# Second cross-attention of 32 heads: the sum of exponentials moved into the next step of VectorE, the output addition moved to the end of the step

**Profiler page.** One profiled execution on the slowest core, in us unless ns is written; L12 is line 12 of the kernel. 1 busy time (PEld: TensorE's weight loads), 2 busy tenths in 40 slices (PEclk: granted clock), 3 DMA queues, 4 the chain that ended last, 5 costly groups with the idle time before them and its releaser, 6 DMA issues. The chain is left out here.

```text
span 2640.7 us, 42869 instructions
## 1 busy us (share of the span) xinstructions
PE 2313.2 (88%) x16316; PEld 1263.7 (48%) x16496; DVE 1856.0 (70%) x3032; ACT 1300.5 (49%) x2526; POOL 1093.2 (41%) x900
## 2 busy tenths in 40 slices
PE   2899999999999999688878886758889887899998
PEld 1565555555555655345444443324444444334444
DVE  6576767767677766567657875828888884887765
ACT  3344444444444444345433343646767764456665
POOL 2233332323332321123335432555565554466665
PEclk9999999999999999799888998879999998899999
DMA  4110101010101000200010001010000000210000
GB/s 167 41 41 1 41 2 41 1 41 2 41 1 41 1 33 1 67 17 25 9 62 9 5 1 30 1 39 25 17 17 25 17 13 1 85 61 17 17 17 17
DMA packets 25713, 72.01 MB, mean 27 GB/s; under 512 B 3170, under 2 KB 12002, under 8 KB 23324
## 3 DMA queue, kind: packets, MB, share of 16 engines
q1 hardware_dynamic: 25500, 69.14, 7.4%
HBM read 63.89 MB, written 4.19 MB: 26 GB/s over the span
## 5 line engine op out<-in xcount | busy, mean ns | idle before, releaser
L524 PE MATMUL a_ring<-a_w,a_ot 128*128 128x512 bf16 x1504 | 336.9, 381 | 2.0 <-issue 0.3
L450 PE MATMUL a_ring<-x_high,a_w 128*128 128x512 bf16 x961 | 296.8, 380 | 1.6
L3134 PE MATMUL f_ring<-f_xt,f_wgu 128*128 128x512 bf16 x877 | 229.3, 381 | 3.3 <-ACT f_part L3207 0.7
L3297 DVE SCALAR_TENSOR_TENSOR f_part<-f_ring,f_s_cols,f_part 128x512 f32<-128x512 f32 x224 | 167.9, 749 | 89.8 <-ACT f_part L3207 86.7
L524 PEld LDWEIGHTS a_ring<-a_w,a_ot 128*128 128x128 bf16 x1536 | 146.0, 98 | 174.8 <-issue 9.5
L392 POOL TENSOR_TENSOR a_q_r<-a_q_se,a_minus_half 128x16 f32<-128x16 f32 x32 | 92.8, 2900 | 328.6 <-DVE a_q_se L706 328.6
L3207 ACT ACTIVATE f_part<-f_ring,f_s_cols 128x512 f32<-128x512 f32 x224 | 153.2, 685 | 118.1 <-PE f_ring L3134 118.0
L3071 POOL TENSOR_TENSOR f_part<-f_part 128x512 f32<-128x512 f32 x112 | 159.4, 1424 | 118.3 <-DVE f_part L3297 118.3
L450 PE MATMUL a_ring<-x_low,a_w 128*128 128x512 bf16 x512 | 194.3, 380 | 1.8 <-issue 0.2
L434 PE MATMUL a_ring<-a_w,ctx_high 128*128 128x256 bf16 x1024 | 171.9, 275 | 25.0 <-DVE a_w L743 21.8
L581 ACT ACTIVATE a_sc<-a_sc 128x1024 f32<-128x1024 f32 x32 | 33.8, 1057 | 314.5 <-DVE a_sc L651 314.5
(11 more groups left out here) (378 smaller groups left out, 5507.0 us busy)
## 6 DMA issues: line engine op xcount, KB each, us to landing
staged<-in_w SPq DMA_DIRECT2D x8, 2560.0 KB, 23.1
staged<-in_f_w SPq DMA_DIRECT2D x14, 768.0 KB, 4.2
x_res<-in_x SPq DMA_DIRECT2D x4, 1024.0 KB, 10.1
ctx_f<-in_ctxT SPq DMA_DIRECT2D x4, 1024.0 KB, 14.7
e_c_f<-in_ctx SPq DMA_DIRECT2D x8, 512.0 KB, 3.5
last_rows_f<-in_ctx SPq DMA_DIRECT2D x16, 256.0 KB, 3.0
last_ct<-in_ctxT SPq DMA_DIRECT2D x16, 256.0 KB, 2.8
out_x<-x_res SPq DMA_DIRECT2D x16, 256.0 KB, 2.0
```

The lines of the kernel that those rows point to most:

```text
L450: last = nc.tensor.matmul(out[:], wg[a][:, cols:cols + HD0], env.xt[b][:, c, (k % NS) * W:(k % NS + 1) * W], start=(c == 0 and i == 0), st ...
L524: last = nc.tensor.matmul(out[:], ot[a][:, h, t * P:(t + 1) * P], wg[b][:, WO0 + h * D:WO0 + (h + 1) * D], start=(h == 0 and i == 0), stop ...
L3134: last = nc.tensor.matmul(bank(key)[:], wgu[:, c, i, k * P:(k + 1) * P], xt[p][:, n % 2, k, :], start=(p == 0), stop=(p == 1))
L3297: nc.vector.scalar_tensor_tensor(acc, bank(key)[:], s_cols[:, s % C3, i, k:k + 1], acc, ALU.mult, ALU.add).then_inc(dve_out, 1)
```

**Starting point.**

| quantity | value |
|---|---|
| time, median of 3 runs | 2641.6 us |
| the profiled execution's own time | 2642.5 us |
| its span | 2640.7 us |
| TensorE busy | 2313.2 us (88%) |
| VectorE busy | 1856.0 us (70%) |
| ScalarE busy | 1300.5 us (49%) |
| GpSimd busy | 1093.2 us (41%) |
| mean granted TensorE clock, share of full | 0.957 |
| subtraction of the maxima (L2034), first and last start | 1382.5 and 1606.3 us |

**Reference program.**

```python
def _L2_xattn_ref(query, key, value, Wq, bq, Wk, bk, Wv, bv, Wo, bo):
    Q = query @ Wq + bq
    K = key @ Wk + bk
    V = value @ Wv + bv
    Q = Q.reshape(B, S, NUM_KV, GROUPS, HEAD_DIM).transpose(0, 2, 3, 1, 4)
    K = K.reshape(B, S, NUM_KV, HEAD_DIM).transpose(0, 2, 1, 3)
    V = V.reshape(B, S, NUM_KV, HEAD_DIM).transpose(0, 2, 1, 3)
    scores = jnp.einsum('bhgqd,bhkd->bhgqk', Q, K) * scale
    w = jax.nn.softmax(scores, axis=-1)
    y = jnp.einsum('bhgqk,bhkd->bhgqd', w, V)
    y = y.transpose(0, 3, 1, 2, 4).reshape(B, S, EMBED)
    return y @ Wo + bo
```

**Modification.** Three pieces of work change their place in the order of their engine. On VectorE the sum and the reciprocal of sequence `s - 1` now stand in step `s`, directly behind `shift(s)`, where the sum of sequence `s` stood behind the evictions of step `s`; the sum waits in addition until the reciprocal before it is done. The addition of an output tile moves from the middle of the step to behind the normalization of a tile. On GpSimd the power that gives the layernorm's factor moves in front of the multiplication by the reciprocals. No operation is added or taken away.

```diff
@@ -1771,6 +1771,8 @@
                 n, i = s // NB2 + 1, s % NB2
                 if s + 3 < B:
                     block_keys(s + 3)
+                for t in turns.get(s + 2, ()):
+                    norm(t)
                 normalize(s)
                 if s == 0:
                     block_values(0)
@@ -1779,8 +1781,6 @@
                     out_weights_low(2 * s - 1)
                 if n < NS and i == 4:
                     block_values(n)
-                for t in turns.get(s + 2, ()):
-                    norm(t)
                 if s >= 8 and s % 4 == 0:
                     quant.factors(pool, s // 2 - 3)
             for t in range(B // 2 - 3, NT, 2):
@@ -2034,6 +2034,8 @@
                 nc.vector.tensor_tensor(flat(sc[:, b % 3]), flat(s_ps[:]), wide(mx), ALU.subtract).then_inc(shifted, 1)
 
             def total(b):
+                if b:
+                    dve.wait_ge(rden_ready, b)
                 dve.wait_ge(ex_done, b + 1)
                 nc.vector.tensor_reduce(den[:], flat(sc[:, b % 3]), AX.X, ALU.add).then_inc(den_done, 1)
                 dve.wait_ge(den_done, b + 1)
@@ -2083,18 +2085,18 @@
             for s in range(STEPS2):
                 if s < B:
                     shift(s)
+                if 1 <= s <= B:
+                    total(s - 1)
                 for t in turns.get(s - 1, ()):
                     turned_low(t)
                 if project.get(s - 1, "-")[0] == "v":
                     values_out(project[s - 1])
-                if s - 1 in out_tile:
-                    add_out(out_tile[s - 1])
                 if s % 2 == 0 and 4 <= s < B + 4:
                     heads_low((s - 4) // 2)
                 for t in turns.get(s + 1, ()):
                     normalized(t)
-                if s < B:
-                    total(s)
+                if s - 1 in out_tile:
+                    add_out(out_tile[s - 1])
                 for t in turns.get(s + 2, ()):
                     moments(t)
                 if s - 1 in out_tile:
```

**After the run.** Change in run time: -0.75%.

The changed kernel takes 2623.81 us (median of four runs, 2619.57 to 2625.38); the kernel before, run beside it, takes 2641.91 us (2641.15 to 2644.24). The ratio is 0.9925, with a 95% interval of 0.9912 to 0.9937: 18.1 us less.

What follows compares the result with a forecast made beforehand. TensorE bounds steps with query projections; elsewhere neither engine is full and VectorE's waits delay TensorE. About 13 us at the end and about 10 us in the blocks gave 2641.6 - 22.6 = 2619 us, range 2608 to 2635.

Steps and rivals of the forecast that it cites:

- stretches with query projections are bound by TensorE at full clock: Steps with a query projection: TensorE busy 15.79 of 16 us at full clock, so VectorE's order can win nothing there.
- About 13 us at the end of the stage: Last four or five pairs of steps: about 3 us won in each, 13 us.
- not all of VectorE's waits come back: From 1400 to 1600 us: VectorE's waits of 39.3 us return only in part, as TensorE's work becomes the bound.
- the 39.3 us of waits that the prediction counted: VectorE's waits in 200 us of the stage: 28.5 us for exponentials and 10.8 us for outputs.
- About 10 us in the blocks: The three blocks before the last pairs of steps: about 10 us won.
- The way to the other side that was named: Heads' low halves behind the sum delay TensorE's mix: sixteen even steps lose 1.5 us each, 2666 us; slower: chance 0.05.
- The 22.7 us that TensorE waited for the subtraction: TensorE's waits for VectorE's subtraction in 200 us of the stage, taken as what is to be had, 22.7 us.
- the quotients would still be ready in time: The quotient is ready some 4 us later but wanted only two steps on, so it should fit.

**Why the prediction was right in direction and place, and where it was too high.**

The prediction was 2619 us, 22.6 us less than before; 2623.8 us were measured, 18.1 us less. The main cause of the outcome is that VectorE no longer waits for the exponentials of its own step. Before, the sum of exponentials stood in the same step as the subtraction that makes them. On ScalarE the exponentials stand behind a copy that waits for TensorE's transposes, which come after the output projection. In a pair of steps without projections VectorE therefore waited 1.47 us for the output, 2.12 us for the exponentials, and 0.52 us for exponentials in the other step, 4.11 us of 14.16 us; 14.16 - 4.11 = 10.05 us, and 10.13 us were measured. With the new order in the last eight steps alone the kernel took 2629.2 us against 2642.1 us; with the old order put back in those steps alone it took 2635.3 us. With VectorE left as it was and only the exponentials moved in front of the copy on ScalarE it took 2624.1 us: the same wait, removed in another place, gave the same time, though with 12.0 us in the blocks and only 2.5 us at the end of the stage. There the output projection took 4.53 us at a granted clock of 0.60 instead of 2.54 us at 1.00, and VectorE waited 3.30 us for it. So it is in part chance that the two times agree so closely.

The Trainium skill, "Perfetto Trace Analysis", section "Optimization Strategy", advises to find the gaps on the engine within the stretch of interest, to see what it waits for there, and to make that start sooner or end faster. This trace agrees: VectorE's busy share over the whole span, 70%, named no cause, while its waits within the stage did, 28.5 us for exponentials between 1400 and 1600 us. In the changed kernel the exponentials were not made to start sooner; their reader was moved a step later.

Point by point:

- That stretches with query projections are bound by TensorE at full clock held in the main: from 1464 to 1480 us TensorE was busy 15.79 of 16 us before and after. The three pairs of steps wholly within query projections took 42.2 us before and 40.9 us after, not quite the nothing that was forecast. The gain in the blocks came from steps 8 to 12 and 16 to 20, which hold the steps without projections: 64.3 us before, 57.5 us after.
- About 13 us at the end of the stage was forecast. From step 22 to step 31 the trace shows 15.2 us less, and the two kernels that differ in the order of the last eight steps alone, from the changed kernel and from the one before, put 11.5 and 12.9 us there.
- The claim that not all of VectorE's waits come back, because TensorE's work becomes the bound, failed at the end of the stage. VectorE became the bound there, 9.82 of 10.13 us busy, with TensorE at 8.22 us, and all 4.11 us of VectorE's waits in a pair but 0.1 us came back. Over the whole stage it held: of the 39.3 us of waits that the prediction counted, the stage won 21.8 us.
- About 10 us in the blocks was the term that was too high: the trace shows 6.6 us. Two things took from it. In the first pair of steps GpSimd's masking of the values stands behind the multiplication by the reciprocals, which now waits for the later sum, and VectorE waited 3.85 us for it where it had waited 0.45 us; that pair of steps took 15.75 instead of 13.88 us. And the low halves of the heads stand behind the later sum, so that TensorE waited up to 2.75 us for them, most in a pair with an eviction of values, where the granted clock was 0.78 (0.80 before).
- The way to the other side that was named, the mix on TensorE waiting for the heads, was thus real but smaller than the gain. With the heads' low halves in front of the sum and the first masking in front of the multiplication, the kernel took 2612.5 us, 11.3 us less than the changed one. Of its 7.3 us within the stage, 3.5 us lie in the first pair of steps, which has no low halves of heads, and so come from the masking; the other 3.8 us are left to the heads.
- The 22.7 us that TensorE waited for the subtraction between 1400 and 1600 us were taken as the whole gain. 6.0 us of them stayed, and TensorE's wait for the heads' low halves rose from 1.9 to 9.1 us. That the sum for the stage came out near the 21.8 us that the trace shows is in part luck: the term for the end was 2.2 us too low and the term for the blocks 3.4 us too high.
- The prediction said that the quotients would still be ready in time, though the sum that they need comes later. That held: TensorE's transposes waited 0.6 us for them between 1400 and 1600 us.

The rest of the difference lies outside the stage. It won 21.8 us in the trace, but the first subtraction came 2.3 us later than before: the stage ahead, with the same instructions, took 3.0 us longer at a lower granted clock, 0.91 instead of 0.93. The two profiled spans differ by 20.1 us, the medians of all runs by 18.1 us. The other two pieces of the change are not the cause. The addition of outputs, moved alone behind a sum that stays in its own step, made the kernel slower, 2649.5 us; the sum then waited 40.6 us for exponentials instead of 28.5 us, and TensorE 29.6 us for the subtraction instead of 22.7 us. With GpSimd's power put back behind the multiplication alone the kernel took 2627.2 us, some 3 us more, not clear of the runs' spread.

**What to carry to other kernels.**

On an engine that works in order, look at what stands behind a wait, not only at its length: a reader of another engine's late result belongs one step later if its own reader has the time. Then look at what the moved work now stands in front of: here the heads and the first values paid for it, and the kernel with both put first took 11.3 us less. Where two waits follow each other in one loop, the second can take back what the first gave: with the exponentials moved on ScalarE instead, the wait for the output at the end of the stage grew from 1.47 to 3.30 us, as the projection ran at a lower clock.

**What the runs showed of the hardware that was not expected.**

In the stage ahead of the changed one TensorE idles 2.00 us before 48 small matmuls. The timeline of TensorE there, of the kernel before and then of the changed kernel:

```profile
1203.79 0.38 PE L1032 MATMUL e_ring<-ident,e_mid 128*128 128x128 f32 x2
1206.17 1.07 PE L1066 MATMUL e_ring<-e_w,e_xt_a 128*64 128x64 bf16 x48 [2.00 <-DVE e_xt_a L1430]
1207.50 0.39 PE L1053 MATMUL e_ring<-e_up,e_mid_t 64*128 64x512 bf16 x1 [0.26 <-issue]
```

```profile
1204.40 0.38 PE L1032 MATMUL e_ring<-ident,e_mid 128*128 128x128 f32 x2
1206.78 1.48 PE L1066 MATMUL e_ring<-e_w,e_xt_a 128*64 128x64 bf16 x48 [2.00 <-DVE e_xt_a L1430]
1208.73 0.60 PE L1053 MATMUL e_ring<-e_up,e_mid_t 64*128 64x512 bf16 x1 [0.47 <-issue]
```

The work and the idle time are the same, yet behind it the clock was full (2.4 GHz; granted 1.00) in one kernel and at its lower level (1.2 GHz; granted 0.52) in the other: 1.07 against 1.48 us, 0.39 against 0.60 us. The next group of these matmuls started 22.5 us later before and 25.5 us later in the changed kernel. From their first to their last start these matmuls (L1066) took 163.7 us before and 166.7 us in the changed kernel. The Trainium skill, "TensorE: Matmul & The Clock Gate", section "What's actually happening", says that the clock goes by how busy the array has been recently and that its changes vary from run to run with where the work falls. In line with this, the same idle time ended either way here. But chance alone need not be all of it: of the eight kernels, with one trace each, the four with the later sum from the first step on all showed 166.7 us and the other four 163.6 to 163.7 us. Nor is this one place all of it, since one of the four, with the old order put back in the last eight steps, had the full clock there (1.07 us). Why a later stage's order should do that stays open.
